# A local-attention network on one core: the score mask moves from TensorE to ScalarE, small attention's products move into the ring, and all queues are ordered anew

## The chip, the cores and the metric

One core of one Trainium2 chip. The time is device microseconds of one execution. The kernel before took 1679.87 us in the median of three runs (1674.56 to 1681.74). It is a full program in float32; only the mask products of the kernel before run in bfloat16.

## The reference, cut to what matters

The input `x` is 4 batches of 512 tokens of 128 features. It is normalised once, and two networks read the result; their outputs are added to `x`.

```python
x = x + attn(xn) + ffn(xn)

def attn(x):                      # "small attention": 16 heads of 8, per token over heads
    q = x @ Wq + bq;  kv = (x @ Wdown + bdown) @ Wup + bup      # rotary on q and k
    att = softmax(einsum('bthd,btgd->bthg', q, k) / sqrt(8))    # 16 x 16 per token
    return einsum('bthg,btgd->bthd', att, v) @ Wout + bout

def ffn(x):                       # 6 layers
    for i in range(6):
        x = attn_layer(shift_tokens(x)) + x     # 16 heads of 64, windows of 32 tokens
        x = ffn_layer(shift_tokens(x)) + x      # layer norm, gelu gate, 341 wide

def attn_layer(x):
    q, k, v = split(x @ Wqkv)                   # q, k: l2 norm, scales, rotary
    sim = q @ k.T * 8                           # own window and the one before
    sim = where(mask, -max, sim)
    return softmax(sim) @ v @ Wo
```

## The kernel before

The work is cut into 24 units: 6 layers by 4 batches, each 4 tiles of 128 tokens. All five engines run an instruction list written out by hand: a function `turn(k)` for each engine names its steps in the order in which its queue has them, and the 24 turns follow each other with `first` and `last` around them. A turn works on several units and tiles at once: `off` is a tile relative to the turn's own unit, so `rotate(k, 4, 0)` belongs to the next unit's first tile. Semaphores alone tie the engines together. An engine that waits holds all that is queued behind it.

For a tile, TensorE (PE) projects to q and k in four products of 512 columns (`proj`, L416). ScalarE (ACT) writes their squares (`squares`). VectorE (DVE) sums these (`squared_norms`, L1266), multiplies by the rotary tables straight from the bank in two instructions (`rotate`, L1256 and L1259, four times a tile), and computes the roots in eight small steps (`norms`, L1277 and L1081 to L1092). GpSimd (POOL) adds the two halves of a rotation (`join`, L1617) and scales by the roots (`scale`, L1627). PE transposes (`to_features`, L439), and ACT brings the result to SBUF (`features`).

The scores of a tile are 128 small products (`local_scores`, L473) into two PSUM banks, 6 and 7. Ahead of them PE writes the mask there by two products of bfloat16 (L467). DVE takes the maximum of the two banks (`score_maxima`, L1292) and subtracts it into `sm` (`shift_scores`, L1302), which frees the banks. ACT takes the exponentials, DVE sums them (L1312) and takes the reciprocal `rinv` (`invert_sums`, L1319), POOL divides (`divide`, L1637). PE transposes the probabilities (L489) and multiplies them with the tokens (`weigh_tokens`, L505). The 16 products of `attention_out` (L520) into bank 7 give attention's output; DVE adds the residual (`middle`, `x`, L1327). Then follow the layer norm of the unit before (`stats`, `norm_tokens`: the statistic `lss` at L1103, a chain of seven small steps, and four TENSOR_SCALARs `xn` at L1346), the gate and value products (`widen`, L572; the first gate and value use banks 7 and 6), the gated product (L1360), `narrow` (L584) and `finish` (L1368).

Small attention's 16 token tiles are worked on in the 16 of the 24 turns whose number is not divisible by 3. Its heads are multiplied and reduced on POOL and DVE; its four PE steps use banks 6 and 7 too. Every fourth turn PE builds the joint value and output weights of a layer (`build_joint`), and in five turns POOL writes the rotary tables of the next layer (`next_tables`, L1602).

All other PE results pass through a ring of three banks (3 to 5). `RING` names the order in which they take the banks; a product waits until its bank's last reader is done.

Of the kernel before, what the change touches and what calls it, by code (L numbers as in the profile page):

```python
# [22 lines left out]
BF16 = mybir.dt.bfloat16  # L23
I32 = mybir.dt.int32
ALU = mybir.AluOpType
# [22 lines left out]
C_ID, C_SEEN, C_SEEN0, C_MASK, C_END = 0, P, 2 * P, 3 * P, 3 * P + 2 * W  # L48
# [14 lines left out]
    [("y", -2, i) for i in range(0, 4)] + [("t", 0, i) for i in range(2, 4)] + [("p", -1, 0)] + [("xt", 0, 0)] + [("p", -1, 1)]  # L63
    + [("y", -1, i) for i in range(0, 4)] + [("t", 1, i) for i in range(0, 4)] + [("m", 0, i) for i in range(0, 4)]
    + [("t", 2, 0)] + [("ln", -1, 0)] + [("t", 2, 1)] + [("p", 0, i) for i in range(0, 2)] + [("t", 2, i) for i in range(2, 4)]
    + [("y", 0, i) for i in range(0, 4)] + [("p", 1, i) for i in range(0, 2)] + [("xn", -1, 0)]
    + [("y", 1, i) for i in range(0, 2)] + [("gate", -1, i) for i in range(1, 3)] + [("val", -1, 1)] + [("t", 3, 0)]
    + [("val", -1, 2)] + [("t", 3, i) for i in range(1, 4)] + [("y", 1, i) for i in range(2, 4)]
    + [("p", 2, i) for i in range(0, 2)] + [("t", 4, i) for i in range(0, 2)]
# [3 lines left out]
TILE_KEYS = ("t", "p", "y")  # L73
UNITS = L * B
# [6 lines left out]
class Turn:  # L81
# [18 lines left out]
    def there(self, kind, off, part):  # L100
        unit = self.unit(off // TILES if kind in TILE_KEYS else off)
        return unit is not None and (kind != "m" or unit[1] == 0)
# [12 lines left out]
def program(nc, x, avec, abias, wq, wdown, wup, wout, wqks, wvt, wo, w1, w2, fvec, qks, cst, atab, ftab, out):  # L115
    ctx = ExitStack()
    with ctx:
# [12 lines left out]
        rowb = sbuf("rowb", [P, 2, P], BF16)  # L130
        maskb = sbuf("maskb", [P, 2 * W], BF16)

# [58 lines left out]
        raw_rows = sm[:, :, :].rearrange("p h k -> p (h k)")[:, 0:C_END - P]  # L191
# [12 lines left out]
        names = """x_loaded x_rest ident_loaded const_loaded a_loaded pool_ready casts pro_chain shift_ready xn0_ready pro_full x_done  # L204
        xcur_ready lat_full lat_ready a_full a_bias a_turned a_rot a_qk a_scores a_max a_sub a_exp a_sums a_inverse a_pv a_weighed a_o ot_full ot_ready at_full acc_done
        mw_loaded qkv_loaded ffn_loaded tabb_loaded tab_ready
        xsa_ready x_moved xsf_ready qk_full sq_ready prod_ready ss_ready norm_ready join_done rot_ready xn_ready
        gate0_full gate0_read val0_full val0_read sc_full sc_used negm_ready p_ready psum_ready rinv_ready pn_ready attn_full x1_ready out_full
# [23 lines left out]

        def ring_take(k, key, *emptied):

            ring_wait(nc.tensor, k, emptied, [key])
            r = ring_place(k, key)[0]
            return ps[:, 3 + r, :], ring_full[r]
# [27 lines left out]
        def _(sp):  # L265
# [71 lines left out]
            sp.dma_start(raw_rows[:, :], cst[:, P:C_END]).then_inc(S["const_loaded"], 16)  # L337
# [19 lines left out]
        def _(pe):  # L357
# [15 lines left out]
            def latent(k):  # L373
                if k.at is None:
                    return
                pe.wait_ge(S["xcur_ready"], k.at + 1)
                if k.v == 1:
                    pe.wait_ge(S["a_loaded"], 7 * 16)
                scores_read(pe, k.count(0))
                mm(ps[0:AL, 6, 0:P], wdn_s[:, :], xcur[:, :], start=True, stop=True).then_inc(S["lat_full"], 1)  # L380

            def attention_qkv(k):
                if k.at is None:
                    return
                pe.wait_ge(S["lat_ready"], k.at + 1)
                mm(ps[:, 6, P:2 * P], xcur[:, :], wq_s[:, :], start=True, stop=True)
                mm(ps[:, 6, 2 * P:4 * P], lat[:, :], wup_s[:, :], start=True, stop=True).then_inc(S["a_full"], 1)

            def heads_to_features(k):
# [3 lines left out]
                scores_read(pe, k.count(2))  # L393
                tr(ps[:, 6, 0:P], on[:, :], ident).then_inc(S["ot_full"], 1)

            def attention_project(k):
                if k.at is None:
                    return
                pe.wait_ge(S["ot_ready"], k.at + 1)
                pe.wait_ge(S["gate0_read"], k.v)  # L400
                mm(ps[:, 7, 0:P], wout_s[:, :], oT[:, :], start=True, stop=True).then_inc(S["at_full"], 1)

            def proj(k, off, n0, n1):

                if k.tile(off) is None:
                    return
# [34 lines left out]
            def local_scores(k, off, half):  # L442
# [5 lines left out]
                if half == 0:  # L448
                    wait(pe, S["sc_used"], k.count(off))
                    if v == 0 and t == 0:  # L450
                        pe.wait_ge(S["casts"], 1)
                        pe.wait_ge(S["pool_ready"], 3)
                        pe.wait_ge(S["x_done"], B)
                    if t == 0 and k.at is not None:
                        pe.wait_ge(S["a_bias"], k.at + 1)
                    if t == 2 and k.at is not None:
                        pe.wait_ge(S["ot_ready"], k.at + 1)
                    if t == 3 and k.at is not None:
                        pe.wait_ge(S["acc_done"], k.at + 1)
# [1290 lines left out]
```

## Time and profile before

| | |
|---|---|
| median of three runs | 1679.87 us |
| the profiled execution | 1678.67 us |
| its span, first to last instruction | 1676.9 us |
| PE, DVE, ACT, POOL busy | 97%, 90%, 63%, 69% |
| PE's part of the chain that ended last | 77% |
| DVE's part | 16% |

### The profile page before, as it was taken

The page shows a single profiled execution, that of the slowest core. Times are in us where ns is not written, and L with a number is a line of the kernel's source. Part 1 is how long each engine was busy: PE and PEld are TensorE (multiplying, and loading weights), DVE is VectorE, ACT ScalarE, POOL GpSimd, SP SyncE. Part 2 cuts the span into 40 slices and gives each one's busy share as a digit, 9 for nine tenths or more (in the row PEclk, how much of TensorE's full clock was granted, in tenths as well). Part 3 has the DMA queues.
Part 4 walks back from the last instruction along what each step waited for, and adds up shares of the span by engine and source line. Part 5 has one row for each costly group of instructions (what it writes and reads, how often), then busy time and mean ns, then how long its engine had stood idle before and what let it go on. Part 6 is the DMA issues. An engine that isn't in the chain of part 4 may idle for free.

```text
span 1676.9 us, 46234 instructions
## 1 busy us (share of the span) xinstructions
PE 1620.6 (97%) x19054; PEld 953.0 (57%) x19054; DVE 1503.1 (90%) x3026; ACT 1058.4 (63%) x1845; POOL 1151.8 (69%) x542
## 2 busy tenths in 40 slices
PE   6899999999999999999999999999999999999998
PEld 4555555555555565555555555556555555555556
DVE  8899979999799997999979999898988999889984
ACT  5667657566575575665756766658566576675653
POOL 4687766777667865778748686686765876667770
PEclk9999999999999999999999999999999999999999
DMA  5110110200102111002021010111100101101020
GB/s 137 38 26 2 26 44 12 51 23 18 26 2 54 26 41 26 8 19 51 5 51 39 2 26 6 50 26 40 26 18 10 51 2 26 39 2 26 2 51 26
DMA packets 78673, 48.34 MB, mean 29 GB/s; under 512 B 6240, under 2 KB 73984, under 8 KB 78464
## 3 DMA queue, kind: packets, MB, share of 16 engines
q1 hardware_dynamic: 78464, 45.38, 11.1%
q8 instruction: 152, 2.49, 0.6%
q14 instruction: 57, 0.47, 0.1%
HBM read 19.93 MB, written 1.05 MB: 13 GB/s over the span
## 4 chain that ended last, share of the span: by engine, by line
PE 77%; DVE 16%; issue 3%; POOL 3%; ACT 1%; POOLq 0%; DMA 0%; DVEq 0%; ACTq 0%
PE banks L520 18%; PE banks L416 16%; PE banks L505 9%; PE banks L439 8%; PE banks L572 7%; PE banks L473 6%; PE banks L489 4%; PE banks L584 4%; DVE ss L1266 2%; DVE sm L1302 2%; DVE negm L1292 2%; DVE ms L1259 1%; DVE prob_sum L1312 1%; DVE rot L1256 1%; PE banks L467 1%
## 5 line engine op out<-in xcount | busy, mean ns | idle before, releaser
L1627 POOL TENSOR_TENSOR rot<-rot,ny 128x1024 f32<-128x1024 f32 x191 | 364.2, 1909 | 310.6 <-DVE ny L1092 303.8
L1617 POOL TENSOR_TENSOR rot<-rot,ms 128x1024 f32<-128x1024 f32 x191 | 451.5, 2365 | 18.6 <-DVE ms L1259 18.6
L416 PE MATMUL banks<-wqk,xsa 128*128 128x512 f32 x768 | 401.2, 614 | 5.4 <-DVE ms L1259 3.5
L520 PE MATMUL banks<-yT,mh 128*128 128x512 f32 x736 | 331.9, 594 | 0.0
L886 ACT ACTIVATE yT<-banks 128x512 f32<-128x512 f32 x384 | 215.3, 594 | 144.0 <-PE banks L505 142.1
L841 ACT ACTIVATE sq<-banks 128x512 f32<-128x512 f32 x384 | 225.9, 597 | 118.6 <-PE banks L416 117.6
L1637 POOL TENSOR_TENSOR pn<-sm,rinv 128x1024 f32<-128x1024 f32 x96 | 184.0, 1917 | 127.9 <-DVE rinv L1319 127.7
L1256 DVE TENSOR_TENSOR rot<-banks,tab 128x512 f32<-128x512 f32 x384 | 259.7, 676 | 11.2 <-ACT sq L841 10.7
L1259 DVE TENSOR_TENSOR ms<-banks,tab 128x512 f32<-128x512 f32 x384 | 261.9, 682 | 0.3 <-POOL rot L1617 0.2
L439 PEld LDWEIGHTS banks<-consts,rot 128*128 128x128 f32 x1536 | 180.4, 142 | 120.6 <-issue 81.0
L1266 DVE TENSOR_REDUCE ss<-sq 128x16 f32<-128x1024 f32 x192 | 231.9, 1211 | 17.6 <-ACT sq L841 17.6
L520 PEld LDWEIGHTS banks<-yT,mh 128*128 128x128 f32 x736 | 136.5, 190 | 167.9 <-issue 167.9
L439 PE MATMUL banks<-consts,rot 128*128 128x128 f32 x1536 | 217.0, 276 | 10.1 <-POOL rot L1627 9.9
L505 PE MATMUL banks<-pT,x_win 64*128 64x256 f32 x1536 | 223.0, 402 | 0.8 <-issue 0.4
L505 PEld LDWEIGHTS banks<-pT,x_win 64*128 64x128 f32 x1536 | 138.7, 186 | 105.2 <-issue 79.8
L862 ACT ACTIVATE kT<-banks 128x512 f32<-128x512 f32 x192 | 106.2, 592 | 124.1 <-PE banks L439 124.0
L416 PEld LDWEIGHTS banks<-wqk,xsa 128*128 128x128 f32 x768 | 124.5, 191 | 95.5 <-issue 71.8
L862 ACT ACTIVATE qT<-banks 128x512 f32<-128x512 f32 x192 | 111.9, 597 | 93.9 <-PE banks L439 93.9
L473 PE MATMUL banks<-kT,qT 64*32 64x64 f32 x12288 | 151.3, 226 | 7.4 <-issue 7.2
L473 PEld LDWEIGHTS banks<-kT,qT 64*32 64x32 f32 x12288 | 130.1, 105 | 44.7 <-issue 44.5
L1292 DVE TENSOR_REDUCE negm<-banks 128x16 f32<-128x1024 f32 x96 | 117.1, 1220 | 29.9 <-PE banks L473 29.9
L877 ACT ACTIVATE pT<-banks 128x512 f32<-128x512 f32 x192 | 107.7, 606 | 51.1 <-PE banks L489 51.1
(140 smaller groups left out, 2027.0 us busy)
## 6 DMA issues: line engine op xcount, KB each, us to landing
x_win<-x_tok SPq DMA_DIRECT2D x144, 128.0 KB, 2.5
wqk<-in_wqks SPq DMA_DIRECT2D x24, 256.0 KB, 2.9
wv_s<-in_wvt SPq DMA_DIRECT2D x6, 512.0 KB, 4.4
wo_s<-in_wo SPq DMA_DIRECT2D x6, 512.0 KB, 5.7
x_win<-x_tok SPq DMA_DIRECT2D x48, 64.0 KB, 2.1
x_win<-x_tok SPq DMA_DIRECT2D x48, 48.0 KB, 2.1
w_s<-in_w SPq DMA_DIRECT2D x6, 341.0 KB, 3.1
w_s<-in_w SPq DMA_DIRECT2D x6, 192.0 KB, 3.1
```

Source lines behind the costliest of these rows:

```text
L416: mm(ps[:, (g * 4 + n) % 3, :], xsa[:, c:c + P], wqk[:, n * 512:(n + 1) * 512], start=True, stop=True).then_inc(S["qk_full"], 1)
L439: last = tr(bank[:, j * P:(j + 1) * P], r[:, c * P:(c + 1) * P], ident)
L473: last = mm(ps[W * i:W * i + W, 6 + e, p * 2 * W:(p + 1) * 2 * W], qT[64 * e:64 * e + 64, t % 2, p, W * i:W * i + W], kT[64 * e:64 * e + 6 ...
L505: last = mm(bank[:, i * 256:(i + 1) * 256], x_win[rows, t, w, :], pT[rows, :, W * w:W * w + W], start=True, stop=True)
L520: last = mm(ps[:, 7, :], mh[:, e, p, :], yT[:, e, p, :], start=(n == 0), stop=(n == 2 * PAIRS - 1))
L841: fn(sq[:, heads, half], ps[:, (g * 4 + n) % 3, :].rearrange("p (h e) -> p h e", e=E // 2), ACT.Square).then_inc(S["sq_ready"], 1)
L862: fn(dst, src, ACT.Copy).then_inc(free, 1)
L1256: nc.vector.tensor_tensor(rot[:, t % 2, heads, here:here + E // 2], src, table(0, here), ALU.mult)
L1259: nc.vector.tensor_tensor(ms[:, heads, there:there + E // 2], src, table(1, there), ALU.mult).then_inc(S["prod_ready"], 1)
L1266: nc.vector.tensor_reduce(ss[:, s * H:(s + 1) * H], sq[:, s * H:(s + 1) * H, :], AXX, ALU.add).then_inc(S["ss_ready"], 1)
L1617: g.tensor_tensor(rot[:, off % 2, heads, :], rot[:, off % 2, heads, :], ms[:, heads, :], ALU.add).then_inc(S["join_done"], 1)
L1627: g.tensor_tensor(rot[:, off % 2, heads, :], rot[:, off % 2, heads, :], ny[:, off % 2, heads].unsqueeze(2).to_broadcast([P, H, E]), ALU.mu ...
```

## The change

Five things change, and the order of all queues with them.

- PE's two mask products are gone. ACT copies the mask from SBUF into banks 6 and 7 (`write_mask`), and the score products add to it. Two float32 mask patterns are loaded instead of three patterns that were cast to bfloat16.
- `write_mask` waits until DVE has taken the scores before out of the banks, and at tiles 1 and 3 also for `x` or the feed-forward result that the banks held. PE waits for `write_mask`.
- Small attention's PE steps no longer use banks 6 and 7 but places of the ring (`lat`, `ot`, `ao`).
- In the head PE writes both banks once from a buffer of zeros (`open_banks`).
- The first unit's tile 0 is projected, squared, rotated and normed wholly ahead of turn 0; in the steady turns these steps stand one place earlier.

```diff
-C_ID, C_SEEN, C_SEEN0, C_MASK, C_END = 0, P, 2 * P, 3 * P, 3 * P + 2 * W
+C_ID, C_MASK, C_END = 0, P, P + 4 * W
 RING = (
-    [("y", -2, i) for i in range(0, 4)] + [("t", 0, i) for i in range(2, 4)] + [("p", -1, 0)] + [("xt", 0, 0)] + [("p", -1, 1)]
+    [("t", 0, 1)] + [("y", -2, i) for i in range(2, 4)] + [("t", 0, i) for i in range(2, 4)] + [("lat", 0, 0)]
...
-                mm(ps[:, 6, P:2 * P], xcur[:, :], wq_s[:, :], start=True, stop=True)
-                mm(ps[:, 6, 2 * P:4 * P], lat[:, :], wup_s[:, :], start=True, stop=True).then_inc(S["a_full"], 1)
+                bank, full = ring_bank(k, ("lat", 0, 0))
+                mm(bank[:, P:2 * P], xcur[:, :], wq_s[:, :], start=True, stop=True)
+                mm(bank[:, 2 * P:4 * P], lat[:, :], wup_s[:, :], start=True, stop=True).then_inc(full, 1)
...
+            def open_banks():
+
+                pe.wait_ge(S["x_done"], B)
+                pe.wait_ge(S["pool_ready"], 3)
+                for e in range(2):
+                    last = mm(ps[:, 6 + e, :], ident, xsf[:, :], start=True, stop=True)
+                last.then_inc(S["banks_open"], 1)
...
                 if half == 0:
-                    wait(pe, S["sc_used"], k.count(off))
...
-                    if t == 1 and k.unit(-1):
-                        pe.wait_ge(S["x1_ready"], v)
-                    if t == 3 and k.unit(-1):
-                        pe.wait_ge(S["x_done"], v + B)
+                    pe.wait_ge(S["mask_ready"], k.count(off) + 1)
                     ring_emptied(pe, k, "t", off, 0, 1, 2, 3)
-                    for e in range(2):
-                        rows = slice(64 * e, 64 * e + 64)
-                        mm(ps[:, 6 + e, :], rowb[rows, 1 if t == 0 else 0, :], maskb[rows, :].unsqueeze(1).to_broadcast([64, PAIRS, 2 * W]),
-                           start=True, stop=False, skip_group_check=True)
...
+            def write_mask(k, off):
+
+                if k.tile(off) is None:
+                    return
+                g = k.count(off)
+                u, t = g // TILES, g % TILES
+                if g == 0:
+                    act.wait_ge(S["const_loaded"], 16)
+                    act.wait_ge(S["banks_open"], 1)
+                wait(act, S["sc_used"], g)
+                if t == 1:
+                    wait(act, S["x1_ready"], u)
+                if t == 3 and u:
+                    act.wait_ge(S["x_done"], u + B)
+                fn(ps[:, 6:8, :].rearrange("p e (h k) -> p (e h) k", k=2 * W),
+                   masks[:, 0 if t == 0 else 1, :].unsqueeze(1).to_broadcast([P, H, 2 * W]), ACT.Copy).then_inc(S["mask_ready"], 1)
...
                 middle(k)
                 rotate(k, 3, 1)
-                squared_norms(k, 3, 0)
                 rotate(k, 3, 2)
+                squared_norms(k, 3, 1)
+                rotate(k, 3, 3)
                 score_maxima(k, 1)
                 shift_scores(k, 1)
                 stats(k)
-                norm_tokens(k, 0, 5)
                 sum_probs(k, 1)
...
+                norm_tokens(k, 6, 7)
                 invert_sums(k, 1)
-                norm_tokens(k, 6, 7)
-                squared_norms(k, 3, 1)
-                rotate(k, 3, 3)
                 norm_tokens(k, 7, 8)
-                norms(k, 3, 0, 1)
+                rotate(k, 4, 0)
                 score_maxima(k, 2)
                 shift_scores(k, 2)
```

**DVE from the layer norm's chain to the scores of tile 2.** In a steady turn before, DVE's queue has, with `prob_sum` and `rinv` the sums of tile 1 and their reciprocal, `lnt` and `lny` the chain of the token norms, `xn` the normalised tokens, `negm` and `sm` the scores of tile 2:

```order
L1312 TENSOR_REDUCE prob_sum<-sm 128x16
L1091 SCALAR_TENSOR_TENSOR lnt<-lnt 128x4
L1319 RECIPROCAL rinv<-prob_sum 128x16
L1092 SCALAR_TENSOR_TENSOR lny<-lnt 128x4
L1266 TENSOR_REDUCE ss<-sq 128x16
L1256 TENSOR_TENSOR rot<-banks,tab 128x16x32
L1259 TENSOR_TENSOR ms<-banks,tab 128x16x32
L1346 TENSOR_SCALAR xn<-xn,mv,lny 128x128 x4
L1277 TENSOR_SCALAR ss<-ss 128x32
L1292 TENSOR_REDUCE negm<-banks 128x16
L1302 TENSOR_TENSOR sm<-banks,negm 128x1024
```

Now the same place reads (the lines of the changed file are 12 higher):

```order
L1103 SCALAR_TENSOR_TENSOR lnt<-lnt 128x4
L1097 TENSOR_TENSOR nt<-nt,ss 128x32
L1104 SCALAR_TENSOR_TENSOR lny<-lnt 128x4
L1331 RECIPROCAL rinv<-prob_sum 128x16
L1358 TENSOR_SCALAR xn<-xn,mv,lny 128x128 x4
L1268 TENSOR_TENSOR rot<-banks,tab 128x16x32
L1271 TENSOR_TENSOR ms<-banks,tab 128x16x32
L1304 TENSOR_REDUCE negm<-banks 128x16
L1314 TENSOR_TENSOR sm<-banks,negm 128x1024
```

The reduction and the rotation between `rinv` and `xn` have moved ahead of tile 1's scores; a rotation of the next unit's tile 0 stands behind `xn`; steps `nt` of tile 3's roots are woven into the chain.

**POOL from the second scaling of tile 2 on.** `rot<-rot,ny` is a scaling, `rot<-rot,ms` a join, `pn` a division. Before, in a plain turn, the division of tile 1 is followed by a scaling of tile 3:

```order
L1627 TENSOR_TENSOR rot<-rot,ny 128x1024
L1617 TENSOR_TENSOR rot<-rot,ms 128x1024
L1637 TENSOR_TENSOR pn<-sm,rinv 128x2x8x64
L1627 TENSOR_TENSOR rot<-rot,ny 128x1024
L1617 TENSOR_TENSOR rot<-rot,ms 128x1024
```

Now, from the same scaling:

```order
L1651 TENSOR_TENSOR rot<-rot,ny 128x1024
L1639 TENSOR_TENSOR rot<-rot,ms 128x1024
L1661 TENSOR_TENSOR pn<-sm,rinv 128x2x8x64
L1639 TENSOR_TENSOR rot<-rot,ms 128x1024
L1651 TENSOR_TENSOR rot<-rot,ny 128x1024 x2
```

The second join of tile 3 has changed places with the first scaling, so a join follows the division.

**PE from the scores of tile 2 to the gate products.** Before (L473 scores, L489 probabilities, L416 projection, L556 normalised tokens, L505 value products, L572 gate and value products):

```order
L473 MATMUL banks<-kT,qT 32x64 x32
L489 MATMUL banks<-consts,pn 128x128 x8
L416 MATMUL banks<-wqk,xsa 128x512
L556 MATMUL banks<-consts,xn 128x128 x4
L505 MATMUL banks<-pT,x_win 128x256 x4
L572 MATMUL banks<-xn,w_s 128x512 x3
```

Now (16 higher for L416, 2 lower for the others):

```order
L471 MATMUL banks<-kT,qT 32x64 x64
L503 MATMUL banks<-pT,x_win 128x256 x4
L554 MATMUL banks<-consts,xn 128x128 x4
L432 MATMUL banks<-wqk,xsa 128x512
L487 MATMUL banks<-consts,pn 128x128 x8
L570 MATMUL banks<-xn,w_s 128x512 x2
L503 MATMUL banks<-pT,x_win 128x256 x4
```

The normalised tokens come earlier in the queue, ahead of a projection and of tile 1's probabilities, and the first value products of tile 1 stand behind the first gate and value product.

## Rows read from the trace of the kernel before

**Rows 1.** The page: the span, and part 1 (busy us, share, instructions).

```profile
span 1676.9 us, 46234 instructions
...
PE 1620.6 (97%) x19054; PEld 953.0 (57%) x19054; DVE 1503.1 (90%) x3026; ACT 1058.4 (63%) x1845; POOL 1151.8 (69%) x542
```

**Rows 2.** PE's groups of instructions (count, busy us, mean ns, idle us before).

```profile
L467 PE MATMUL banks<-maskb,rowb 64*128 64x512 bf16 x192 | 38.3, 384 | 4.4 <-issue 2.5 <-ACT kT L862 0.6
```

**Rows 3.** DVE's timeline, a plain turn: start us, us, instruction, idle before.

```profile
723.33 0.69 DVE L1327 TENSOR_TENSOR x<-banks,xT 128x512 f32<-128x512 f32 x1 [0.39 <-PE banks L520]
723.93 0.68 DVE L1256 TENSOR_TENSOR rot<-banks,tab 128x512 f32<-128x512 f32 x1
...
725.13 1.21 DVE L1266 TENSOR_REDUCE ss<-sq 128x16 f32<-128x1024 f32 x1
...
731.15 0.86 DVE L1103 TENSOR_SCALAR lss<-mv 128x4 f32<-128x4 f32 x1
732.12 0.17 DVE L1081 TENSOR_SCALAR lnt<-lss 128x4 int32<-128x4 int32 x1
...
734.25 0.25 DVE L1319 RECIPROCAL rinv<-prob_sum 128x16 f32<-128x16 f32 x1
734.41 0.10 DVE L1092 SCALAR_TENSOR_TENSOR lny<-lnt 128x4 f32<-128x4 f32 x1
...
736.75 1.11 DVE L1346 TENSOR_SCALAR xn<-xn,mv,lny 128x128 f32<-128x128 f32 x4
...
739.11 1.22 DVE L1302 TENSOR_TENSOR sm<-banks,negm 128x1024 f32<-128x1024 f32 x1
```

**Rows 4.** POOL's timeline in the same stretch.

```profile
729.62 2.37 POOL L1617 TENSOR_TENSOR rot<-rot,ms 128x1024 f32<-128x1024 f32 x1
734.58 1.90 POOL L1637 TENSOR_TENSOR pn<-sm,rinv 128x1024 f32<-128x1024 f32 x1 [2.60 <-DVE rinv L1319]
```

**Rows 5.** PE's timeline in the same stretch.

```profile
723.12 0.60 PE L439 MATMUL banks<-consts,rot 128*128 128x128 f32 x4
723.56 1.88 PE L416 MATMUL banks<-wqk,xsa 128*128 128x512 f32 x4
725.38 0.39 PE L467 MATMUL banks<-maskb,rowb 64*128 64x512 bf16 x2
725.70 1.48 PE L473 MATMUL banks<-kT,qT 64*32 64x64 f32 x128
...
738.85 1.14 PE L505 MATMUL banks<-pT,x_win 64*128 64x256 f32 x8
740.48 1.53 PE L572 MATMUL banks<-xn,w_s 128*128 128x512 f32 x3 [0.48 <-DVE sm L1302]
```

**Rows 6.** DVE's and POOL's timelines, a turn with table writes.

```profile
533.90 2.41 DVE L1346 TENSOR_SCALAR xn<-xn,mv,lny 128x128 f32<-128x128 f32 x4
536.23 0.72 DVE L1277 TENSOR_SCALAR ss<-ss 128x32 f32<-128x32 f32 x1
...
534.12 2.78 POOL L1602 TENSOR_TENSOR tab<-tab_base,qk_vec 128x256 f32<-128x256 f32 x4 [0.50 <-DVE ms L1259]
```

**Rows 7.** Line 1346 alone: count, shortest, median and longest duration in ns.

```profile
L1346 DVE TENSOR_SCALAR xn<-xn,mv,lny x92: 336/343/790, 128.9 to 1620.8; 128x128 f32<-128x128 f32 x92
```

**Rows 8.** DVE's timeline, a turn with joint weights.

```profile
589.25 0.69 DVE L1327 TENSOR_TENSOR x<-banks,xT 128x512 f32<-128x512 f32 x1 [0.39 <-PE banks L520]
...
607.12 1.22 DVE L1302 TENSOR_TENSOR sm<-banks,negm 128x1024 f32<-128x1024 f32 x1
```

**Rows 9.** PE's timeline behind a wait.

```profile
1230.90 2.05 PE L473 MATMUL banks<-kT,qT 64*32 64x64 f32 x128
```

**Rows 10.** Stretches: busy us and count by engine, granted clock, DMA, GB/s.

```profile
1226.00:1230.00 4.00, 2.23 (x13) 1.03 (x11) 3.79 (x5) 2.56 (x5) 1.90 (x1) 1.00 0.01 2
1230.10:1233.50 3.40, 3.14 (x133) 2.57 (x134) 2.93 (x11) 0.00 (x0) 1.83 (x1) 0.50 0.02 5
```

**Rows 11.** ACT's timeline: one exponential of 1024 elements.

```profile
758.51 1.07 ACT L869 ACTIVATE sm<-sm 128x1024 f32<-128x1024 f32 x1
```

More of the change, by code:

```diff
@@ L73 @@
 TILE_KEYS = ("t", "p", "y")
+ATTENTION_KEYS = ("lat", "ot", "ao")
 UNITS = L * B
@@ L101, in there @@
         unit = self.unit(off // TILES if kind in TILE_KEYS else off)
+        if kind in ATTENTION_KEYS:
+            return self.at is not None
         return unit is not None and (kind != "m" or unit[1] == 0)
@@ L378, in latent @@
                     pe.wait_ge(S["a_loaded"], 7 * 16)
-                scores_read(pe, k.count(0))
-                mm(ps[0:AL, 6, 0:P], wdn_s[:, :], xcur[:, :], start=True, stop=True).then_inc(S["lat_full"], 1)
+                bank, full = ring_take(k, ("lat", 0, 0))
+                mm(bank[0:AL, 0:P], wdn_s[:, :], xcur[:, :], start=True, stop=True).then_inc(S["lat_full"], 1)
             def attention_qkv(k):
@@ L398, in attention_project @@
                     return
-                pe.wait_ge(S["ot_ready"], k.at + 1)
-                pe.wait_ge(S["gate0_read"], k.v)
-                mm(ps[:, 7, 0:P], wout_s[:, :], oT[:, :], start=True, stop=True).then_inc(S["at_full"], 1)
+                ring_emptied(pe, k, "ot", 0, 0)
+                bank, full = ring_take(k, ("ao", 0, 0))
+                mm(bank[:, 0:P], wout_s[:, :], oT[:, :], start=True, stop=True).then_inc(full, 1)
+            def open_banks():
[4 more added lines that the diff above has]
+                last.then_inc(S["banks_open"], 1)
             def proj(k, off, n0, n1):
-                if k.tile(off) is None:
+                if k.tile(off) is None or (k.v >= 0 and k.count(off) == 0):
                     return
@@ L796, in heads_to_features @@
                 if k.at is not None:
[L797 to L805 removed]
+                    bank, free = ring_read(act, k, ("ot", 0, 0))
+                    fn(oT[:, :], bank[:, 0:P], ACT.Copy).then_inc(free, 1)
             def normalise_input(b):
@@ L834, in squares @@
             def squares(k, off, n):
-                if k.tile(off) is None:
+                if k.tile(off) is None or (k.v >= 0 and k.count(off) == 0):
                     return
@@ L958, in turn @@
-                squares(k, 3, 2)
-                joint(k, 2, 3)
-                shift_input(k, 1)
-                squares(k, 3, 3)
-                joint(k, 3, 4)
-                features(k, 2, 0, 1)
+                squares(k, 3, 2)
+                write_mask(k, 1)
+                squares(k, 3, 3)
+                shift_input(k, 1)
+                joint(k, 0, 2)
+                features(k, 2, 0, 1)
+                shift_middle(k)
+                features(k, 2, 1, 2)
+                probs(k, 0, 0, 1)
@@ L1238, in attention_store @@
                     return
-                dve.wait_ge(S["at_full"], k.at + 1)
-                nc.vector.tensor_scalar(accT[:, bass.ts(k.at, P)], ps[:, 7, 0:P], avs[:, A_BOUT:A_BOUT + 1], None,
-                                        ALU.add).then_inc(S["acc_done"], 1)
+                bank, free = ring_read(dve, k, ("ao", 0, 0))
+                nc.vector.tensor_scalar(accT[:, bass.ts(k.at, P)], bank[:, 0:P], avs[:, A_BOUT:A_BOUT + 1], None,
+                                        ALU.add).then_inc(free, 1)
             def rotate(k, off, n):
-                if k.tile(off) is None:
+                if k.tile(off) is None or (k.v >= 0 and k.count(off) == 0):
                     return
@@ L1261, in squared_norms @@
             def squared_norms(k, off, s):
-                if k.tile(off) is None:
+                if k.tile(off) is None or (k.v >= 0 and k.count(off) == 0):
                     return
@@ L1268, in norms @@
             def norms(k, off, i0, i1):
-                if k.tile(off) is None:
+                if k.tile(off) is None or (k.v >= 0 and k.count(off) == 0):
                     return
@@ L1448, in turn @@
                 invert_sums(k, 3)
+                squared_norms(k, 5, 0)
                 rotate(k, 5, 2)
+                squared_norms(k, 5, 1)
+                rotate(k, 5, 3)
+                norms(k, 5, 0, 1)
             def first(k):
@@ L1614, in join @@
                     return
+                if k.count(off) == 0 and s == 1:
+                    return
                 heads = slice(s * H, (s + 1) * H)
@@ L1622, in scale @@
                 if k.tile(off) is None:
+                    return
+                if k.count(off) == 0 and s == 1:
                     return
```

328 lines of the change are left out of this document (159 added, 169 removed).

## Prediction

> **What bounds the kernel now.** I read the page's first part first: TensorE (PE) is busy 97% of a span of 1676.9 us, VectorE (DVE) 90%, ScalarE 63%, GpSimd (POOL) 69% [rows 1]. That invites the conclusion that whatever leaves PE comes off the time. The change takes 192 mask products off PE [rows 2]; a pair stands 0.32 us ahead of the first score product (725.38 to 725.70) [rows 5], so 96 pairs are 31 us. Whether those 31 us are worth anything depends on where they stand, so I next read one turn by timelines, engine by engine. The kernel has 24 turns of about 67 us, and 23 of them have the feed-forward part of the unit before.
>
> A turn falls into two stretches. In the first, DVE sets the pace. It starts when the last attention product lets DVE write `x` (723.33), and ends when DVE has moved the scores of tile 2 out of their banks (739.11 + 1.22 = 740.33) [rows 3]. That is 17.0 us, and the reader should see that no row in it has an idle time behind it except the first, which waits for PE. PE's first gate product starts at 740.48, 0.15 us after DVE's end, and its 0.48 us of idle time is put down to that very row, `sm` L1302 [rows 5]. In the second stretch, from the gate product to the next unit's last attention product, PE is nearly without idle time and DVE has room. So a turn costs DVE's first stretch plus PE's second one, and work taken off PE in the first stretch saves nothing.
>
> **The wait that decides.** A TENSOR_SCALAR of DVE stands still while a POOL instruction runs. In [rows 3] the one that writes `lss` at 731.15 takes 0.86 us; POOL's join runs from 729.62 to 731.99 [rows 4], and the row ends at 732.01. The four that normalise the tokens (`xn`) take 1.11 us at 736.75, when POOL has been idle since 736.48 [rows 3, 4]. In one of the five turns in which POOL writes the rotary tables they take 2.41 us (533.90), because POOL's four instructions, 0.7 us each, start at 534.12 [rows 6]: the first `xn` goes through, and each of the others waits for a POOL instruction to end (up to 790 ns for one, against 343) [rows 7].
>
> In the kernel before, the reciprocal of tile 1's sums (734.25) releases POOL's division, which starts 0.33 us later and takes 1.90 us [rows 3, 4]. DVE has a reduction and a rotation between that reciprocal and `xn`, 2.5 us, so the division has ended by then. In the changed order the reciprocal stands directly ahead of the four `xn`, and the reduction and the rotation stand ahead of the scores of tile 1. POOL's queue has the division and then the second join of tile 3, which by then waits for nothing (its rotation is 6 us old) and follows at once.
>
> So I expect, counted from the reciprocal's start: `xn` 1 at 0.16 us (as the row after the reciprocal does in [rows 3]), the division at 0.33, `xn` 2 at 0.42 and therefore held to 2.23; then the join, 2.37 us, holds `xn` 3 to about 4.6; POOL's next instruction waits for DVE's roots, so `xn` 4 is free. The four end near 4.9 rather than 1.3: 3.6 us more in each of 23 turns. The Trainium skill (SBUF — State Buffer, section "Who interferes with whom") calls this pair of ports an exclusive lock, held for the whole instruction, which the first to issue gets. The rows of `lss` and `xn` above agree with that.
>
> **DVE's stretch, term by term.** A reduction (1.21) leaves it and the first rotation of tile 4 (1.20: 723.93 to 725.13) comes in [rows 3]: zero. Four root steps of tile 3 are woven into the chain of the token norms; a step of that chain is 0.17 us (732.12) [rows 3], so they cost between 0 and 0.7; I take 0.3, since they fill gaps between dependent steps. The 0.69 us that `lss` waited for the join (0.86 less 0.17) goes, because POOL now stands waiting for the reciprocal at that point: minus 0.7, or 0 if POOL is late. The blocked `xn`: plus 3.6. The stretch becomes 17.0 - 0.7 + 0.3 + 3.6 = 20.2 us.
>
> There are 23 such turns (92 `xn` rows by four) [rows 7]. In 13 plain ones, 3.2 us each: 41.6. In five with tables the stretch was 17.0 + 1.30 (`xn` 2.41) + 0.54 (`ss` at 536.23, 0.72) = 18.8 [rows 6]; the tables still meet some DVE rows, so 20.4 now: 8.0. In five in which PE builds the joint weights it was 589.25 to 608.34, 19.1 us [rows 8], with DVE waiting for PE; PE has time there now, so 20.2: 5.5. Sum: 55 us.
>
> **PE's stretch.** Two of a turn's four mask pairs stood here: minus 0.64. One group of value products of tile 1 (1.14, at 738.85) and one group of transposes (0.44, 723.12 to 723.56) come in from the first stretch, one projection (0.91, two in 723.56 to 725.38) goes out to it [rows 5]; net about zero. Small attention's projection now splits the scores of tile 3, and there is one more change between 64-row and 128-row work: 0.1 to 0.2 each. I take +0.3 a turn, 22 times: 7 us; bounds -0.3 and +0.8.
>
> **PE's clock.** PE had 17.36 - 0.48 = 16.9 us of work between 723.12 and the gate [rows 5]. Two mask pairs, the value products and the transposes leave, so 14.7 remain in 20.5: PE stands almost 6 us, most of it ahead of the transposes of `xn`. Between 1226 and 1230 PE was busy 2.23 of 4.00 us, and the granted clock from 1230.1 to 1233.5 was 0.50 (1.2 of 2.4 GHz) [rows 10]; 128 score products then took 2.05 us (1230.90) [rows 9] rather than 1.48 (725.70) [rows 5]. If each of 18 turns (not those with joint weights, where PE has work) has such a fall, it costs at most 3.4 / 2 = 1.7 us and nothing where DVE is waited for anyway. I take 0.6: 11 us; bounds 0 and 31.
>
> **What costs nothing.** The mask written by ScalarE: a ScalarE row of 1024 elements is 1.07 us [rows 11], 96 of them 103 us, on an engine with 37% idle. Its new wait (DVE has left the banks, or `x` or the feed-forward result is written) holds what is queued behind it, evacuations of PE's banks above all. In the first stretch PE waits for DVE anyway. Ahead of tile 3 PE has transposes, a projection and value products, 2.5 us, against 0.7 (DVE's last sum) and 1.1 (mask): hidden; uncovered it would be 1.1 a turn, 25 us. Small attention's products hold a ring bank each for a few microseconds; the ring had no long wait; 0 to 10 us. In the head two bf16 casts go and two products that open the banks come: 0, bounds -3 and +3.
>
> **Sum.** The profiled execution took 1678.67 us (span 1676.9 and 1.8 around it), 1.2 below the median shown. 1678.7 + 55 + 7 + 11 = 1752.
>
> **Rivals.**
> - *The `xn` rows are not held.* It would need the division to start 0.7 us later after the reciprocal than in [rows 3, 4]. Then the stretch is 16.6: 13 times -0.4, five times about -1.9, five times -2.5, together -27; PE's +7 stays, the clock costs nothing: 1658. Against it: all four rows in the table turn behave as told. For it: the joint turns and the masks gain as meant. 14%.
> - *Only the division holds them*, the join slipping behind all four: 18.4 a stretch, 13 times +1.4, five times -0.3, five times -0.7: +13; PE +7, clock +4: 1703. For it: no row shows DVE's second wait behind a long POOL instruction, only behind 0.7 us ones. 11%.
> - *More is held than TENSOR_SCALARs.* The Trainium skill says in the same section that a DVE instruction with both inputs in SBUF is also held by a POOL instruction that reads SBUF; no run here shows one that starts under a POOL instruction, so the trace neither confirms nor denies it. As a mechanism of this kernel: the root steps of tile 2 and the shift of the small scores, now queued where POOL joins, would wait up to 2.37 us [rows 4] in the 16 attention turns, at the point where DVE is latest: +38, 1790. 6%.
> - *Nothing moves beyond noise* (a mixture of the first two; within 0.5% is about what a measurement of this kernel cannot tell from no change): 5%.
>
> The forecast itself, 1715 to 1790, has 64%. The range 1690 to 1790 takes in the case of one hold and most of the third rival. Faster: 14% (the first rival), same: 5%, slower: 81%.
>
> **What would show it.** In the changed profile: `xn` four at a time in about 4.7 us, in every turn, with the division and the join over them; DVE's stretch near 20 us; the gate product still 0.15 us behind `sm`; PE's idle time named after `xn` and `sm`; PE's busy share down to some 91%, and the granted clock at 0.50 after some of these waits. I am wrong if `xn` stays at 1.1, or if PE is found waiting for the mask, the ring or small attention instead.

## The result and the profile after

The changed kernel takes 1757.66 us (median of four runs, 1755.43 to 1758.0), the kernel before 1679.28 beside it: a ratio of 1.0467 [1.0443, 1.0492]. It is 78.4 us slower; the forecast was 1752, 72 slower. In the changed kernel line numbers of DVE are 12 higher than before.

The page's first part, which answers to [rows 1], shows PE busier in us although 192 products are gone, and DVE busier by 50 us with the same 3026 instructions:

```profile
span 1756.2 us, 45931 instructions
...
PE 1628.3 (93%) x18866; PEld 957.6 (55%) x18866; DVE 1553.3 (88%) x3026; ACT 1145.0 (65%) x1939; POOL 1151.7 (66%) x542
```

Line 1358 (`xn`) alone, against [rows 7]: median and longest duration (ns) have gone from 343 and 790 to 1132 and 2401, and PE now waits for it 23 times.

```profile
L1358 DVE TENSOR_SCALAR xn<-xn,mv,lny x92: 299/1132/2401, 128.5 to 1697.2; 128x128 f32<-128x128 f32 x92
...
  PEld banks L554: 48.4, 23
  PE banks L554: 39.2, 23
```

A plain turn, DVE first, as in [rows 3] (start us, us, instruction):

```profile
755.31 0.69 DVE L1339 TENSOR_TENSOR x<-banks,xT 128x512 f32<-128x512 f32 x1
...
764.34 0.17 DVE L1115 TENSOR_SCALAR lss<-mv 128x4 f32<-128x4 f32 x1
...
766.98 0.25 DVE L1331 RECIPROCAL rinv<-prob_sum 128x16 f32<-128x16 f32 x1
767.14 4.71 DVE L1358 TENSOR_SCALAR xn<-xn,mv,lny 128x128 f32<-128x128 f32 x4
771.77 0.68 DVE L1268 TENSOR_TENSOR rot<-banks,tab 128x512 f32<-128x512 f32 x1
...
774.21 1.22 DVE L1314 TENSOR_TENSOR sm<-banks,negm 128x1024 f32<-128x1024 f32 x1
```

POOL in the same stretch, as in [rows 4]:

```profile
767.30 1.90 POOL L1661 TENSOR_TENSOR pn<-sm,rinv 128x1024 f32<-128x1024 f32 x1 [4.13 <-DVE rinv L1331]
769.17 2.34 POOL L1639 TENSOR_TENSOR rot<-rot,ms 128x1024 f32<-128x1024 f32 x1
```

And PE, as in [rows 5]:

```profile
768.59 1.14 PE L503 MATMUL banks<-pT,x_win 64*128 64x256 f32 x8
771.91 0.66 PE L554 MATMUL banks<-consts,xn 128*128 128x128 f32 x4 [2.17 <-DVE xn L1358]
773.10 1.70 PE L432 MATMUL banks<-wqk,xsa 128*128 128x512 f32 x2 [0.54 <-DVE ms L1271]
774.60 1.91 PE L487 MATMUL banks<-consts,pn 128*128 128x128 f32 x8
776.30 2.20 PE L570 MATMUL banks<-xn,w_s 128*128 128x512 f32 x4
```

The reader is to see the two POOL rows lying over the four `xn`, which take 4.71 us instead of 1.11; then PE's wait of 2.17 us; then rows of PE that take twice as long as usual (eight transposes in 1.91 us; 1.04 where the granted clock is 1.00); and the gate product at 776.30, 0.87 us behind the end of `sm` (775.43) and not 0.15. The windows say why (us, busy us and count of PE, PEld, DVE, ACT, POOL, granted clock, DMA): behind the wait the granted clock is 0.50, 1.2 of 2.4 GHz.

```profile
769.00:773.40 4.40, 1.69 (x13) 1.03 (x10) 4.40 (x6) 2.16 (x4) 2.51 (x2) 1.00 0.00 0
773.50:776.90 3.40, 3.40 (x11) 2.28 (x10) 3.26 (x8) 0.95 (x2) 0.61 (x1) 0.50 0.00 0
```

Where the 79.3 us between the two spans lie, added up over the trace by the forecast's own cut of a turn. "DVE" is from the start of `x` to the end of the second `sm` behind it; "gate" is the rest from the last attention product to the first gate product; "PE" is from there to the next unit's last attention product.

| term | forecast | measured |
|---|---|---|
| DVE, 13 plain turns (mean 16.9, now 20.0) | +41.6 | +41.0 |
| DVE, 5 turns with tables (18.6, now 20.25) | +8.0 | +8.3 |
| DVE, 5 turns with joint weights (18.9, now 21.1) | +5.5 | +11.1 |
| gate, 23 turns | clock +11 | +6.8 |
| PE, 22 stretches | +7 | +7.8 |
| ahead of the first and behind the last of these | 0, -3 to +3 | +1.3 and +3.1 |

### The profile page after: what moved, and what is told of

Its sections match the earlier page's. It is cut to its first block, busy times and chain, and to the rows that moved or that the text cites. A ratio compares the mean times of both kernels' runs of the same rounds, so it can differ in the third digit from the quotient of the medians.

```text
span 1756.2 us, 45931 instructions
## 1 busy us (share of the span) xinstructions
PE 1628.3 (93%) x18866; PEld 957.6 (55%) x18866; DVE 1553.3 (88%) x3026; ACT 1145.0 (65%) x1939; POOL 1151.7 (66%) x542
## 4 chain that ended last, share of the span: by engine, by line
PE 64%; DVE 14%; issue 11%; POOL 6%; ACT 3%; POOLq 0%; DMA 0%; DVEq 0%; ACTq 0%
PE banks L518 18%; PE banks L432 14%; PE banks L503 8%; PE banks L455 6%; PE banks L570 5%; PE banks L487 4%; PE banks L471 3%; PE banks L582 2%; POOL rot L1639 2%; DVE ms L1271 2%; DVE rot L1268 2%; DVE xn L1358 2%; POOL rot L1651 2%; POOL pn L1661 2%; DVE sm L1314 1%
## 5 line engine op out<-in xcount | busy, mean ns | idle before, releaser
L432 PE MATMUL banks<-wqk,xsa 128*128 128x512 f32 x768 | 406.5, 627 | 18.1 <-DVE ms L1271 17.1
L895 ACT ACTIVATE yT<-banks 128x512 f32<-128x512 f32 x384 | 208.6, 597 | 82.7 <-PE banks L503 82.7
L518 PEld LDWEIGHTS banks<-yT,mh 128*128 128x128 f32 x736 | 132.7, 190 | 132.0 <-issue 132.0
L432 PEld LDWEIGHTS banks<-wqk,xsa 128*128 128x128 f32 x768 | 129.3, 194 | 124.8 <-issue 96.5
L854 ACT ACTIVATE kT<-banks 128x512 f32<-128x512 f32 x192 | 114.3, 596 | 119.2 <-PE banks L455 119.2
L471 PEld LDWEIGHTS banks<-kT,qT 64*32 64x32 f32 x12288 | 129.3, 105 | 44.8 <-ACT banks L870 23.3
L1324 DVE TENSOR_REDUCE prob_sum<-sm 128x16 f32<-128x1024 f32 x96 | 116.8, 1217 | 37.9 <-ACT sm L878 36.7
L570 PE MATMUL banks<-xn,w_s 128*128 128x512 f32 (+1 forms) x276 | 133.5, 620 | 5.3 <-DVE sm L1314 5.3
```

What stands on the lines that cost most here:

```text
L432: mm(ps[:, (g * 4 + n) % 3, :], xsa[:, c:c + P], wqk[:, n * 512:(n + 1) * 512], start=True, stop=True).then_inc(S["qk_full"], 1)
L471: last = mm(ps[W * i:W * i + W, 6 + e, p * 2 * W:(p + 1) * 2 * W], qT[64 * e:64 * e + 64, t % 2, p, W * i:W * i + W], kT[64 * e:64 * e + 6 ...
L518: last = mm(ps[:, 7, :], mh[:, e, p, :], yT[:, e, p, :], start=(n == 0), stop=(n == 2 * PAIRS - 1))
L570: mm(bank[0:m, :], w1_s[:, c0:c0 + m], xnT, start=True, stop=True).then_inc(full, 1)
```

## The experiments

Two theories stood against each other. The hold: POOL's division and join, released by a reciprocal that now stands directly ahead of the `xn`, hold these. The layout: the mask on ScalarE, the ring or the new queues cost the time themselves.

**e1, the hold undone in the changed kernel.**

```
-                invert_sums(k, 1)
                 norm_tokens(k, 7, 8)
+                invert_sums(k, 1)
```

> The changed kernel with one swap in VectorE's order: the four xn stand ahead of the reciprocal of tile 1's sums instead of behind it. By the theory (the division and the join, released by that reciprocal, hold the xn) the xn go back to about 1.15 us for four, 3.6 us less in each of 23 turns: 1757.7 - 83 = 1675; TensorE's waits for the xn go with it, and with them its falls to the lower clock, up to 15 more: 1660 to 1675, and not more than 1680. By the rival that PE's wait for the mask, or the new order of the ring, costs the time, the xn fall as well but the total stays above 1735. By the rival that the xn are merely late on DVE for another reason, they stay above 2.3 us.

Measured: 1678.32 us, ratio to before 0.9998 [0.9989, 1.0007]. The swap of two neighbours in DVE's queue gives back 79.3 us, all that the change had cost; that is below the bound of 1680, but 3 us above the 1660 to 1675 that I had expected. Its `xn` line:

```profile
L1358 DVE TENSOR_SCALAR xn<-xn,mv,lny x92: 339/342/348, 128.7 to 1617.9; 128x128 f32<-128x128 f32 x92
```

DVE's stretch in a plain turn is 16.57 us and has no idle time. So the loss is the hold, and what remains of the change comes out at nothing: the stretches up to the gate are 10.3 us shorter than before in all, PE's 7.0 longer, the head 1.5 and the tail 2.1 longer.

**e2, one of the two holds undone.**

```
-                divide(k, 1)
                 join(k, 3, 1)
+                divide(k, 1)
```

> The changed kernel with one swap in GpSimd's order: the second join of tile 3 ahead of the division of tile 1 instead of behind it. The division still starts beside the xn, the join no longer follows it. By the theory only one of the two instructions holds them: four xn in about 2.6 us instead of 4.7 (the first one free, the second one held to the division's end, two free behind it), and the step that writes lss may be held by the join, up to 0.7 us as before the change. Net -1.4 to -2.1 us in 23 turns: 1709 to 1726. If each POOL instruction held DVE by a fixed sum whatever its length, or the reciprocal alone slowed the xn, they would stay at 4.7 or go to 1.1 and the total would stay at 1757 or fall to 1675.

Measured: 1715.64 us, ratio 1.0225 [1.021, 1.024]. DVE in a plain turn, and POOL beside it:

```profile
744.77 1.17 DVE L1115 TENSOR_SCALAR lss<-mv 128x4 f32<-128x4 f32 x1
...
748.53 2.66 DVE L1358 TENSOR_SCALAR xn<-xn,mv,lny 128x128 f32<-128x128 f32 x4
```

```profile
741.24 4.67 POOL L1639 TENSOR_TENSOR rot<-rot,ms 128x1024 f32<-128x1024 f32 x2
748.69 1.90 POOL L1661 TENSOR_TENSOR pn<-sm,rinv 128x1024 f32<-128x1024 f32 x1 [2.78 <-DVE rinv L1331]
```

The `xn` give back 2.05 us, and `lss`, a row of 512 numbers, waits 1.0 us for the join that now runs there, until 745.94 (the two joins end at 745.91). A held row costs what is left of POOL's instruction, not a sum of its own.

**e3, the hold put into the kernel before.**

```
                 norm_tokens(k, 5, 6)
-                invert_sums(k, 1)
                 norm_tokens(k, 6, 7)
                 squared_norms(k, 3, 1)
                 rotate(k, 3, 3)
+                invert_sums(k, 1)
                 norm_tokens(k, 7, 8)
...
                 divide(k, 1)
+                join(k, 3, 1)
                 next_tables(k)
                 scale(k, 3, 0)
-                join(k, 3, 1)
```

> The kernel before (masks by TensorE, its own ring) with only the hold put in: the reciprocal of tile 1's sums moved behind the rotation, directly ahead of the xn, and on GpSimd the second join of tile 3 directly behind the division. By the theory the four xn go from 1.11 to about 4.7 us in all 23 turns: up to 3.6 x 23 = 83, less 0.7 a turn where the step that wrote lss is no longer held by the join, less in the turns with tables or joint weights, which had time to lose: 1679 + 45 to 80, 1725 to 1760. By the rivals (mask on ScalarE, ring, small attention cost the time) it stays within 10 of 1679.

Measured: 1760.29 us, ratio 1.0492 [1.0477, 1.0508], 0.3 us above the range that I had given the hold. Masks, ring and PE's order are those of before, and the kernel is as slow as the changed one; DVE's stretches are 81.7 us longer in all than before, the whole of the span's growth (81.3):

```profile
772.21 0.24 DVE L1319 RECIPROCAL rinv<-prob_sum 128x16 f32<-128x16 f32 x1
772.37 4.71 DVE L1346 TENSOR_SCALAR xn<-xn,mv,lny 128x128 f32<-128x128 f32 x4
```

With e1 this shows the hold to be enough for the whole loss and needed for it. The layout falls as a theory of it.

**e4, e1 with the mask back on PE.**

```
-                    pe.wait_ge(S["mask_ready"], k.count(off) + 1)
+                    wait(pe, S["sc_used"], k.count(off))
...
+                        mm(ps[:, 6 + e, :], rowb[...], maskb[...], start=True, stop=False)
-                write_mask(k, 0)   (and 1, 2, 3)
```

> As e1_xn_first, with the mask back on TensorE: two bf16 products of 64 rows ahead of the score products of each tile, as before the change, and ScalarE's mask rows, the opening products of the banks and the wait for the mask gone. Everything else is that of e1. It prices the mask part alone. If TensorE's work in its own stretch is what the mask saves (two pairs of 0.32 us in 23 turns, the other two pairs beside DVE's stretch): 15 us slower than e1. If ScalarE's mask is waited for as much as it saves (0.35 us behind DVE's last sum per tile): the same as e1, or faster.

Measured: 1682.68 us, ratio 1.0033 [1.0019, 1.0047]. Moving the mask is worth 4.4 us here, out of 31 us of products and against the 15 us that I had expected at most. In the stretches up to the gate it is worth nothing (416.6 against 416.4 us over 23 turns), as forecast. In PE's it gives 3.3 us where two pairs a turn (0.64 x 22) would be 14; PE's work there fell by 8.4 and its idle time rose by 5.1, nearly all of it single stops for which the profile names no releaser. The mask rows also make ScalarE late: they stand ahead of the shifted copies of `x`, and PE's idle time for these is 22.2 us with the mask on ScalarE (e1, first row) and 9.2 without (e4, second row). But that idle time lies in the stretches up to the gate, which are equally long in both, so it costs nothing. Why PE's work fell by less than 14 was not taken apart.

```profile
PE banks L544 <- ACT xsf L815: 22.2, 21, 1.1
```

```profile
PE banks L550 <- ACT xsf L820: 9.2, 22, 0.6
```

**e8, the mask alone in the kernel before.**

```
                 token_major(k, 0)
+                write_mask(k, 0)          ScalarE, and three more
...
+                narrow(k, 2, 3)           PE, moved
                 proj(k, 5, 0, 1)
                 to_features(k, 3, 2, 4)
-                narrow(k, 2, 3)
```

> The kernel before with the mask part alone: ScalarE writes the mask into the banks (ahead of its copies of tile -1's second probabilities, of the joint weights, of tile 4's squares and of tile 1's values, one row of 1.0 us per tile), the score products add to it, the mask products are gone; the last narrowing products stand ahead of a projection and two groups of transposes instead of behind them, so that tile 3's mask has something to hide behind. Small attention's banks, the ring and all other orders are those of before; its products share the score banks, so the mask also waits for them. By the forecast's reading (work taken off TensorE in DVE's stretch is worth nothing, in TensorE's own stretch 0.64 us a turn, the mask's wait hidden): 15 us less than before, 1665. By the rival that each mask's wait (0.35 us and more) is not hidden: as before or up to 20 slower. If the mask as such cost what the changed kernel lost: 1750.

Measured: 1755.63 us, ratio 1.0452 [1.0432, 1.0472]: 75 us slower, where I expected 15 faster. The `xn` are at 341 ns; it is PE that waits (waits of PE: us, times, longest):

```profile
PE banks L461 <- ACT banks L866: 46.3, 64, 2.4
PE banks L445 <- POOL rot L1635: 25.4, 22, 4.3
PE banks L477 <- ACT qT L844: 22.3, 17, 1.3
```

PE's stretches are 48.5 us longer than before and those up to the gate 19.1. In the changed kernel that wait is 3.3 us in 11 cases (23.3 in 67 for the weight loads, 84.6 in 89 here). So that the mask's wait costs nothing holds for the order that comes with the change, not for the mask as such; how much of the 75 us is due to the places that I chose for the four rows stays open. This kernel does not compute the network (relative error 0.08): small attention's products still use part of the two banks between the mask's uses, and I take that for the reason. The Trainium skill (PSUM — Partial Sum Buffer, "The four PSUM rules") says that a product that starts a sum clears the marks of its bank, and that a later one overwrites where the mark is clear; by that rule the scores would overwrite the mask outside small attention's columns. No run here tests that apart.

**e7, the changed kernel with PE's wait filled.**

```
+                bank, full = ring_take(k, ("xn", -1, 0))
+                for i in range(10):
+                    mm(bank[:, 0:P], ident, ident, start=True, stop=True)
                 pe.wait_ge(S["xn_ready"], k.v)
-                bank, full = ring_take(k, ("xn", -1, 0))
```

> The changed kernel with ten products of 128 x 128 ahead of the wait for xn, into the bank that the transposes of xn then overwrite (1.6 us of work that computes nothing, in a wait of 1.7 to 2.2 us, 23 times). It prices the clock: in the changed kernel the gate product comes 9 us later in all behind DVE's last scores than the usual 0.15 us, and the granted clock is 0.50 in some 14 stretches that follow this wait. If the falls come from that wait: they go, and 5 to 9 us with them, 1749 to 1753. If they come from elsewhere in the stretch: no change; if the added products themselves are late: up to 10 slower.

Measured: 1749.94 us, ratio 1.0415 [1.04, 1.0431]: 7.7 us less than the changed kernel, for products that compute nothing. The same plain turn, PE and the window (the ten added products have twenty rows):

```profile
767.33 2.50 PE L553 MATMUL banks<-consts 128*128 128x128 f32 x20
769.67 0.60 PE L556 MATMUL banks<-consts,xn 128*128 128x128 f32 x4
770.10 1.02 PE L432 MATMUL banks<-wqk,xsa 128*128 128x512 f32 x2
770.96 1.04 PE L487 MATMUL banks<-consts,pn 128*128 128x128 f32 x8
772.13 1.96 PE L572 MATMUL banks<-xn,w_s 128*128 128x512 f32 x4
```

```profile
769.60:774.00 4.40, 4.27 (x21) 2.31 (x19) 4.26 (x9) 3.16 (x5) 1.16 (x1) 1.00 0.00 0
```

In this turn the clock stays at 1.00, and in 19 of 23 turns the gate product is back to 0.15 us behind `sm`. In three turns it is 3 to 4 us late: there the added products themselves took 4.13 to 4.48 us instead of 2.50, at a granted clock of 0.50. In two of them PE had stopped just before (1.97 and 2.31 us) with no releaser in the profile. The windows of these two:

```profile
345.00:348.40 3.40, 3.40 (x19) 3.40 (x18) 3.26 (x8) 0.35 (x1) 1.01 (x1) 0.50 0.00 0
911.60:915.00 3.40, 3.40 (x18) 3.40 (x17) 3.26 (x8) 0.88 (x2) 0.88 (x1) 0.50 0.00 0
```

The three turns lose 11 us, and in the other 20 the gate comes 8.9 us earlier in all than in the changed kernel. So the 7.7 us are what a gain and a loss leave, with single stops of PE elsewhere in them, and not the price of the clock. An estimate of that price comes from the changed kernel's own trace: its gates are 9.0 us later in all than 0.15 us behind `sm`, and 6.9 us at the lower clock lie behind a gate, where they cost at most half of that: 9 to 12 us.

**e5, e6, e9, e10: towards a faster kernel.** All four begin with e1.

```
                 squares(k, 3, 3)
+                shift_middle(k)           e5; then features, shift_input, joint
-                shift_input(k, 1)         e9: shift_input only behind tokens(k)
...
                 local_scores(k, 3, 1)     e9, on PE
+                attention_project(k)      (before: between the two halves)
```

e5: 

> As e1_xn_first, with one more swap, in ScalarE's order: the shifted copies of x (read by the transposes to tokens) ahead of the shifted copies of the next input and of the copies of the joint weights, instead of behind them. In e1 TensorE sits 1.04 us ahead of those transposes in 21 turns (22 us in all), and in the turns with joint weights DVE sits 1.45 us, most of it behind the copy of the tokens. If that wait sets the end only where DVE stands too (the five joint turns, and the two or three others with such a gap): 5 x 1.5 and some = 7 to 10 us less than e1, 1668 to 1671. If TensorE's 22 us were on the path: 1656. If the wait in the joint turns is for something else than ScalarE's order: the same as e1.

Measured: 1680.78, ratio 1.0005 [0.9995, 1.0016]. A miss. PE's 22 us of idle time only moved on, to products whose bank ScalarE empties later now:

```profile
PE banks L487 <- ACT qT L854: 20.3, 17, 1.2
```

e6 (as e5, with `rotate(k, 4, 0)` behind `shift_scores(k, 2)` on DVE and `proj(k, 4, 3, 4)` behind the first value product on PE, and ScalarE's squares of it behind the first gate): 

> As e5, with the first rotation of tile 4 (two rows of 0.6 us) moved out of DVE's stretch, behind the scores of tile 2, and with it the last projection of tile 4 on TensorE behind the first gate and value products, and ScalarE's squares of it behind the first gate. DVE's stretch loses 1.2 us; TensorE's work stays the same over a turn, 0.9 us of it moves to its own stretch. If DVE's stretch sets the end and TensorE has 1.0 us idle in it: up to 1.0 in 23 turns less the 0.2 or so that the two no longer fit: 10 to 23 us less than e5, 1648 to 1660. If TensorE is already the bound in both stretches: the same as e5.

Measured: 1693.45, ratio 1.0081 [1.0062, 1.01]. A miss with the wrong sign. The stretches up to the gate lose 7.7 us against e5, PE's gain 17.9: with 1.2 us less on DVE, PE is the bound there (DVE now waits for the scores, 42.6 us in 48 cases, against 27.8 in 32 in e5), and the projection lengthens the other stretch in full.

```profile
DVE negm L1304 <- PE banks L471: 42.6, 48, 3.3
```

e9: 

> A kernel meant to beat both: e1_xn_first with two orders changed. On ScalarE the shifted copies of x and the copy of the tokens stand ahead of the next input's shifted copies (in e5 TensorE's wait only moved on to the next products, since the evacuations behind these copies came later; here they do not). On TensorE small attention's projection stands behind both halves of tile 3's scores instead of between them. If ScalarE's order is what TensorE and, in the joint turns, DVE wait for: 5 joint turns lose up to 1.4 us and the split costs no longer 0.13 us in 16 turns: e1 less 5 to 10, 1668 to 1674. If TensorE is the bound anyway: within 3 of e1.

Measured: 1673.5, ratio 0.9967 [0.9955, 0.9979]. The fastest of the study, some 6 us ahead of the kernel before and 84 ahead of the changed one. The gain is not where I put most of it: the joint turns are no faster (DVE's stretch 18.5 to 18.85 us; 18.15 in e1), PE's stretches are 4.5 us shorter. In a joint turn DVE no longer waits for the copy of the tokens, but for the exponentials:

```profile
866.11 1.22 DVE L1324 TENSOR_REDUCE prob_sum<-sm 128x16 f32<-128x1024 f32 x1 [1.46 <-ACT sm L878]
```

e10 (as e9, with the four early `norms(k, 3, ...)` steps joined to the later four): 

> As e9, with the four root steps of tile 3 that stand among the token norms moved behind the scores of tile 2, out of DVE's stretch. I had priced them at 0.3 us a turn, between 0 and 0.7. If DVE's stretch sets the end: 0.3 x 18 = 5 us less than e9 and at most 12. If TensorE's work in that stretch (16.3 us against DVE's 16.6) is as long: 0 to 4. If the roots, now later, hold up GpSimd's scaling and with it TensorE's transposes of tile 3: slower by some us.

Measured: 1676.5, ratio 0.9981 [0.9972, 0.9991]; not told apart from e9 with certainty, and no gain. In plain turns DVE's stretch stays at 16.57 us, so the four root steps cost nothing in the place that they had in e9.

## Why the prediction was right, and where its steps were off

**The mechanism and its size.** The forecast had the `xn` start 0.16 us behind the reciprocal's start, the division at 0.33, the second `xn` held to 2.23, the third to 4.6, and the end at 4.9. The rows above give 0.16, 0.32, and an end at 4.87. Plain turns came out at 20.1 us against 20.2 and turns with tables at 20.1 to 20.45 against 20.4. In the plain turn `lss` takes 0.17 us and not 0.86, as forecast, and what is left for the root steps is 0.2 us, where I took 0.3. e1 and e3 settle the cause.

**The joint turns: the term that missed.** I put them at 20.2 us, from 19.1 "with DVE waiting for PE", since "PE has time there now"; they take 21.1. The reading of the kernel before was already half wrong. In the turn of [rows 8] the longer of DVE's two waits is for ScalarE:

```profile
593.66 0.69 DVE L1256 TENSOR_TENSOR rot<-banks,tab 128x512 f32<-128x512 f32 x1 [1.40 <-ACT sq L841]
...
595.79 1.23 DVE L1292 TENSOR_REDUCE negm<-banks 128x16 f32<-128x1024 f32 x1 [0.84 <-PE banks L473]
```

In one such turn of the changed kernel DVE waits 0.94 us, all of it for ScalarE:

```profile
908.05 0.87 DVE L1109 BATCH_NORM_STATS2 st<-xn 128x6 f32<-128x128 f32 x4 [0.77 <-ACT xn L918]
...
909.72 1.22 DVE L1324 TENSOR_REDUCE prob_sum<-sm 128x16 f32<-128x1024 f32 x1 [0.17 <-ACT sm L878]
```

On ScalarE the copies of the joint weights and of the next input stand ahead of the shifted `x` and of the tokens. I had looked at PE and DVE in these turns and not at the queue between them. That its order is the cause is not shown: in e9 the tokens come earlier, and the wait only moves to the exponentials. From 900.35 to 912.95 ScalarE has no idle time in this turn, so its work there may be the bound. The term is short by 5.6 us, about as much as the forecast of the span (6).

**The clock** was right in kind, and 11 us lies within the estimate above (9 to 12). The falls come in 13 turns, not 18. The sum behind it has a slip: the 14.7 us of work that remain for PE leave out the projection (0.91) that the prediction itself moves into this stretch. Measured over the 23 turns, PE stands 3.9 us a turn between the last attention product and the gate, not almost 6, and 1.7 of it ahead of the transposes of `xn`, not most of it. My own sign for the step, "the gate product still 0.15 us behind `sm`", contradicted it: where the clock falls, the gate is late.

**PE's stretch** was taken at +7 and came out at +7.8. PE's busy time in these 22 stretches rose by 8.5 us (6.9 in e1, 6.5 in e2, 6.1 in e7, all with the same order of PE but for e7's added products), so the size is about right, though its parts were not measured. That the total agrees is partly luck: it is +7.0 in e1, +3.4 in e2 and +1.6 in e7, because single stops of PE of up to 2.6 us with no releaser in the profile differ from one kernel to the next. **Head and tail**, taken at zero, were +4.4 (+2.5 in e7). The gate's row in the table stays 4.2 us under the clock's 11; that these two differences cancel is luck as well.

**"What costs nothing"** held for the total, since e1 equals the kernel before, but not as I argued it. I saw the mask's wait hidden behind PE's other work; in e4 that holds, even though later copies of ScalarE are late, and e8 shows the wait itself once the order is another.

**The rivals.** That the `xn` are not held would have given 1658 by my sum; e1, which is that case, gave 1678. I had credited the turns with tables and joint weights with 2 to 2.5 us each; in e1 the joint turns still take 18.15 us, some 9 us more in all than by my sum, with DVE waiting for ScalarE and for PE. The stretches between DVE's end and the gate are 4.9 us longer than before and head and tail 3.6, which I had at zero. The single hold was put at 1703 and measured at 1715.6 in e2, where `lss` is held too. The third rival's rule is true here, and cheap: see below. PE's busy share, which I expected at some 91%, is 93%: products at the lower clock count as busy, 1628.3 us here against 1602.9 for the same products in e1.

## What to carry to other kernels

On two engines that hold each other up, as DVE and POOL do here, look at what an instruction releases, not only at what it waits for: a reciprocal of 0.25 us cost 79 us because it set two instructions of POOL off ahead of four of DVE. Before swapping neighbours in a queue, ask which other engine starts at that moment and what it will lie over. Work taken off an engine is worth something only in the stretch where that engine sets the end (e4), and the wait for its new owner can cost more than it saves (e8).

## What the runs showed of the hardware

When POOL has two instructions ready, DVE's held rows pass one at a time: in all 23 turns of the changed kernel one `xn` runs at the end of the division and the next only at the end of the join. With the two queued back to back the four `xn` take 4.71 us, with the division alone 2.66 (e2).

DVE instructions with both inputs in SBUF are held as well. The kernel before had no such row under a POOL instruction; in e1, 38 of 38 (lines 1099 and 1104) that started under one ended with it. The scores of tile 2 end at 742.97, the join of tile 3 at 743.73 and the next row at 743.78:

```profile
742.88 0.90 DVE L1099 SCALAR_TENSOR_TENSOR nt<-nt 128x32 f32<-128x32 f32 x1
```

```profile
741.37 2.36 POOL L1639 TENSOR_TENSOR rot<-rot,ms 128x1024 f32<-128x1024 f32 x1
```

The row takes 0.19 us when free. The Trainium skill (SBUF — State Buffer, "Who interferes with whom") says this of a POOL instruction that reads SBUF; the trace agrees. In the changed kernel these holds add up to some 9 us and lie outside the stretch that DVE sets. Reductions, the reciprocal (20 of 20 in e1) and rows with one input in a PSUM bank went on under POOL at their usual durations, the TENSOR_SCALAR that writes `accT` from a bank among them (16 of 16 in the kernel before): what the prediction says of TENSOR_SCALARs holds for those from SBUF to SBUF.
